# First FFN product moved ahead of the preceding tile's second product, with the programs of VectorE, ScalarE and the DMA queue reordered to match

**Trace summary.** One profiled execution on the slowest core, in us unless ns is written; L12 is line 12 of the kernel. 1 busy time (PEld: TensorE's weight loads), 2 busy tenths in 40 slices (PEclk: granted clock), 3 DMA queues, 4 the chain that ended last, 5 costly groups with the idle time before them and its releaser, 6 DMA issues.

```text
span 803.0 us, 12617 instructions
## 1 busy us (share of the span) xinstructions
PE 598.6 (75%) x4378; PEld 432.0 (54%) x4378; DVE 636.2 (79%) x1159; ACT 398.1 (50%) x661; POOL 359.5 (45%) x302
## 2 busy tenths in 40 slices
PE   0215759888788896886977978987977977977443
PEld 0213747666574674755846657755745745745211
DVE  6993895797897987989789789879778769778851
ACT  0536443354464454644545446555555555564442
POOL 3486737655656576566565665212213113112200
PEclk9998779899999999999999999999988988998865
DMA  6920105121212202212122022122112112021022
GB/s 241 414 104 27 36 5 181 25 60 27 46 42 46 60 26 46 57 31 56 26 51 67 26 47 55 46 46 60 27 36 57 27 35 57 26 38 42 14 39 44
DMA packets 85315, 48.04 MB, mean 60 GB/s; under 512 B 73780, under 2 KB 75188, under 8 KB 84380
## 3 DMA queue, kind: packets, MB, share of 16 engines
q1 hardware_dynamic: 84844, 44.40, 21.1%
q10 hardware_dynamic: 432, 3.15, 1.1%
HBM read 24.07 MB, written 10.96 MB: 44 GB/s over the span
## 4 chain that ended last, share of the span: by engine, by line
DVE 46%; PE 22%; issue 10%; ACT 5%; DMA 4%; POOL 1%; DVEq 1%; POOLq 0%; ACTq 0%; SPq 0%
PE bank L1006 9%; DVE arena L834 7%; PE bank L1020 7%; DVE arena L844 6%; DVE small L846 6%; DMA arena<-arena 4%; PE bank L922 3%; PE bank L1039 2%; DVE attn_work L765 2%; DVE arena L797 2%; DVE small L789 2%; DVE arena L861 2%; DVE attn_work L761 2%; DVE arena L783 2%; ACT arena L556 2%
## 5 line engine op out<-in xcount | busy, mean ns | idle before, releaser
L992 PEld LDWEIGHTS bank<-xT,wqkv_sb 128*128 128x128 f32 x2016 | 230.8, 192 | 9.7 <-issue 9.6
L992 PE MATMUL bank<-xT,wqkv_sb 128*128 128x128 f32 x2016 | 232.8, 276 | 0.0
L405 POOL TENSOR_TENSOR small<-small 128x1 f32<-128x1 f32 x63 | 75.7, 1201 | 292.2 <-DVE small L838 164.6
L1006 PE MATMUL bank<-w2T,arena 128*128 128x512 bf16 x336 | 105.5, 472 | 75.9 <-DMA arena<-arena 75.9
L521 ACT ACTIVATE arena<-arena 128x512 f32<-128x512 f32 x84 | 53.0, 630 | 154.7 <-DVE arena L822 152.4
L822 DVE SCALAR_TENSOR_TENSOR arena<-bank,small,arena 128x512 f32<-128x512 f32 x84 | 61.8, 747 | 77.3 <-PE bank L1020 75.7
L1006 PEld LDWEIGHTS bank<-w2T,arena 128*128 128x128 bf16 x336 | 36.8, 118 | 124.6 <-issue 86.3
L1020 PE MATMUL bank<-w1T,arena 128*128 128x512 bf16 x336 | 91.9, 423 | 13.8 <-DMA arena<-arena 13.8
L1065 PE MATMUL bank<-wout_sb,arena 128*128 128x512 f32 x168 | 77.0, 601 | 1.8 <-DVE arena L861 1.8
L834 DVE SCALAR_TENSOR_TENSOR arena<-arena,small 128x512 f32<-128x512 f32 x84 | 59.9, 764 | 21.6 <-ACT arena L546 21.6
L1020 PEld LDWEIGHTS bank<-w1T,arena 128*128 128x128 bf16 x336 | 36.8, 110 | 62.3 <-issue 21.6
(11 more groups left out here) (143 smaller groups left out, 1010.4 us busy)
## 6 DMA issues: line engine op xcount, KB each, us to landing
arena<-in_L_ffn_w_dram SPq DMA_DIRECT2D x2, 4096.0 KB, 22.0
h_sb<-token_rows SPq DMA_DIRECT2D x21, 256.0 KB
out_dram<-arena SPq DMA_DIRECT2D x20, 256.0 KB
token_rows<-kst SPq DMA_DIRECT2D x16, 256.0 KB, 2.6
wqkv_sb<-in_L_attn_w_qkv_dram SPq DMA_DIRECT2D x1, 3072.0 KB, 24.6
token_rows<-in_txt_dram SPq DMA_DIRECT2D x1, 1232.0 KB
w1T<-in_x_dram SPq DMA_DIRECT2D x1, 1024.0 KB, 5.7
wout_sb<-in_L_attn_w_out_dram SPq DMA_DIRECT2D x1, 1024.0 KB, 19.1
```

Source lines behind the costliest of these rows:

```text
L405: nc.gpsimd.tensor_tensor(dst, ve, neg_half, ALU.pow).then_inc(dst_sem, 1)
L992: ins = nc.tensor.matmul(bank[:, f * P:(f + 1) * P], wqkv_sb[:, k, w0 + f * P:w0 + (f + 1) * P], xT[:, k, :], start=(k == 0), stop=(k == D ...
L1006: ins = nc.tensor.matmul(ps_o[:, :], yqT[:, f, :], w2T[:, f, :], start=(f == 0), stop=(f == FC - 1))
```

**Old kernel.**

| | before |
| --- | --- |
| median of 3 runs | 807.04 us (804.53 to 812.67) |
| profiled execution, its own time | 804.75 us |
| its span in the trace | 803.0 us |
| granted TensorE clock, mean | 0.909 |
| DVE busy (VectorE) | 636.2 us, 79% |
| PE busy (TensorE matmul) | 598.6 us, 75% |
| ACT busy (ScalarE) | 398.1 us, 50% |
| POOL busy (GpSimd) | 359.5 us, 45% |

**Computes.**

```python
h = concat([ssm_rows(x), txt], axis=1)               # (8, 333, 512)
# attention, 16 heads of 32, decay scan along the sequence
q, k, v = split(layernorm(h) @ w_qkv, 3)
q, k = elu(q) + 1, elu(k) + 1
kv   = decay_scan(k * v)                             # s_t = decay * s_(t-1) + x_t
ksum = decay_scan(k)
den  = clip(sum(q * ksum, axis=-1), 1e-6)            # per head
h = h + (q * kv / den) @ w_out
# feed-forward, 512 -> 2048 -> 512, activations quantised per row, weights ternary
def bitlinear(x, w, b):
    scale = 127 / clip(max(abs(x)), 1e-5)
    return clip(round(x * scale), -128, 127) / scale @ ternary(w).T + b
f = layernorm(gelu(bitlinear(layernorm(h), w1, b1))) # gamma, beta
h = h + bitlinear(f, w2, b2)
```

**Modification.** On TensorE, all four groups of the first product of tile s now stand ahead of the second product of tile s-1; the transposes that spread the denominators stand between the two halves of the second product; and the k product, which was split around the attention's output product, now follows it whole. On the DMA queue the transpose of `xqT` goes ahead of the first half of `yqT`. On VectorE the quantisation before the first product (`quantise1`) goes ahead of the one before the second (`quantise3`), whose multiply-add is now `affine3`; the scan of k*v is split off and follows the last bias addition; the mean is split off from `norm3`; `norm1_apply` follows `divide`. On ScalarE the four gelus are together, with the spreading of the denominators after them and the evacuation of `xT` after the squares. `den_all` shares its buffer with `xn`.

```diff
--- before.py
+++ after.py
@@ -74,6 +74,7 @@
         h_sb = sb("h_sb", [P, 2, D])
         xn = sb("xn", [P, D])
         xT = sb("xT", [P, DC, P])
+        den_all = xn
         attn_work = sb("attn_work", [P, 7 * D])
         eqk = attn_work[:, 0:2 * D].rearrange("p (a n) -> p a n", a=2)
         qs = attn_work[:, 2 * D:3 * D]
@@ -101,7 +102,6 @@
         square_out = arena[:, 1, 3 * FF + D:3 * FF + 3 * D].bitcast(bf16)
         z3b = square_out
         z1b = arena[:, 1, 3 * FF + 3 * D:3 * FF + 7 * D // 2].bitcast(bf16)
-        den_all = arena[:, 1, 3 * FF + 3 * D:3 * FF + 4 * D]
 
 
         early = w1T[:, :, :].rearrange("p a n -> p (a n)").bitcast(f32)
@@ -291,11 +291,10 @@
                 sp.dma_start_transpose(xqT, z1b).then_inc(xqT_ready, 16)
 
             def step(s, half, rows):
+                if has(s, 0):
+                    transpose_z1(s)
                 if has(s, -1):
                     transpose_z3(s - 1, 0)
-                if has(s, 0):
-                    transpose_z1(s)
-                if has(s, -1):
                     transpose_z3(s - 1, 1)
                 if has(s, 3):
 
@@ -525,19 +524,15 @@
                 if rows:
                     rows_out(s + K_LEAD)
                 if has(s, 0):
-                    gelu(s, half, (0, 1))
-                if has(s, 2):
-                    xT_out(s + 2)
+                    gelu(s, half, range(FG))
                 if has(s, 1):
 
                     act.wait_ge(dinv_ready, s + 2)
-                    wait_reuse(act, spread_done, s + 1)
+                    act.wait_ge(xn_T, s + 2)
                     nc.scalar.activation(den_all[:, :].rearrange("p (h d) -> p h d", h=HEADS),
                                          den_inv.unsqueeze(2).to_broadcast([P, HEADS, D // HEADS]), ACT.Copy
                                          ).then_inc(den_all_ready, 1)
                 if has(s, 0):
-                    gelu(s, half, (2, 3))
-
                     act.wait_ge(mean3_ready, s + 1)
                     if has(s, -1):
                         for g in range(2):
@@ -546,6 +541,8 @@
                         nc.scalar.activation(square_out[:, 512 * j:512 * j + 512],
                                              ff[half][:, 512 * j:512 * j + 512], ACT.Square, bias=neg_mean3,
                                              accum_out=squares3[:, j:j + 1]).then_inc(squared3, 1)
+                if has(s, 2):
+                    xT_out(s + 2)
                 if has(s, 2):
                     exps(s + 2)
                 if has(s, 0):
@@ -734,19 +731,28 @@
                 dve.wait_ge(rstd1_ready, t + 1)
                 if not is_static(t) or t > 0:
                     dve.wait_ge(xn_T, t)
+                    wait_reuse(dve, spread_done, t)
                 V.tensor_scalar(xn[:, :], h_sb[:, half, :], mean1[:, 0:1], rstd1, SUB, MULT
                                 ).then_inc(xn_ready, 1)
 
+            def feature_map(t, i):
+
+                dve.wait_ge(exps_ready, 4 * t + 4 - 2 * i)
+                V.scalar_tensor_tensor(kx[:, 1, :] if i else eqk[:, 0, :], eqk[:, i, :], 1.0, (ps_k if i else ps_q)[:, :],
+                                       MIN, ADD).then_inc(phi_ready, 1)
+
+            def scan_of(t, a):
+                dve.wait_ge(carried, 2 * t + 2)
+                V.tensor_tensor_scan(scan[:, a, :], decay_pattern[:, :], kx[:, a, :], 0.0, MULT, ADD
+                                     ).then_inc(scanned, 1)
+
             def feature_maps(t):
-
-                for n, i in enumerate((1, 0)):
-                    dve.wait_ge(exps_ready, 4 * t + 2 * n + 2)
-                    V.scalar_tensor_tensor(kx[:, 1, :] if i else eqk[:, 0, :], eqk[:, i, :], 1.0, (ps_k if i else ps_q)[:, :],
-                                           MIN, ADD).then_inc(phi_ready, 1)
+                feature_map(t, 1)
 
                 dve.wait_ge(qkv_done, 3 * t + 3)
                 dve.wait_ge(phi_ready, 2 * t + 1)
                 V.tensor_tensor(kx[:, 0, :], kx[:, 1, :], ps_v[:, :], MULT).then_inc(kv_ready, 1)
+                feature_map(t, 0)
 
                 state = scan.rearrange("p a (k c t) -> p a k c t", k=DC, c=BATCH)
                 first = kx.rearrange("p a (k c t) -> p a k c t", k=DC, c=BATCH)
@@ -760,10 +766,7 @@
                     dve.wait_ge(carry_ready, 2 * t + 1 + a)
                     V.tensor_tensor(first[:, a, :, :, 0], first[:, a, :, :, 0], carry[:, a], ADD
                                     ).then_inc(carried, 1)
-                for a in (1, 0):
-                    dve.wait_ge(carried, 2 * t + 2)
-                    V.tensor_tensor_scan(scan[:, a, :], decay_pattern[:, :], kx[:, a, :], 0.0, MULT, ADD
-                                         ).then_inc(scanned, 1)
+                scan_of(t, 1)
                 dve.wait_ge(phi_ready, 2 * t + 2)
                 dve.wait_ge(scanned, 2 * t + 1)
                 V.tensor_tensor(qs, eqk[:, 0, :], scan[:, 1, :], MULT).then_inc(qs_ready, 1)
@@ -822,11 +825,13 @@
                     V.scalar_tensor_tensor(ff[half][:, 512 * j:512 * j + 512], ps_f[j % 2][:, :], r1,
                                            b1_bc[:, 512 * j:512 * j + 512], MULT, ADD).then_inc(gpre_ready, 1)
 
-            def norm3(t, half):
+            def mean3(t):
                 dve.wait_ge(gelu_ready, 4 * t + 4)
                 V.tensor_reduce(sum3, sums3, AX.X, ADD).then_inc(sum3_ready, 1)
                 dve.wait_ge(sum3_ready, t + 1)
                 V.tensor_scalar(neg_mean3, sum3, -1.0 / FF, None, MULT).then_inc(mean3_ready, 1)
+
+            def norm3(t, half):
                 dve.wait_ge(mean3_ready, t + 1)
                 for j in range(FG):
                     part = ff[half][:, 512 * j:512 * j + 512]
@@ -837,11 +842,14 @@
                 dve.wait_ge(square3_ready, t + 1)
                 V.tensor_scalar(ve3, square3, 1.0 / FF, LN_EPS, MULT, ADD).then_inc(ve3_ready, 1)
 
-            def quantise3(t, half):
+            def affine3(t, half):
                 y = ff[half]
                 dve.wait_ge(rstd3_ready, t + 1)
                 dve.wait_ge(yg_ready, 4 * t + 4)
                 V.scalar_tensor_tensor(y, y, rstd3, beta_bc, MULT, ADD).then_inc(y_ready, 1)
+
+            def quantise3(t, half):
+                y = ff[half]
                 dve.wait_ge(y_ready, t + 1)
                 V.tensor_reduce(amx3, y, AX.X, MAX, apply_absolute_value=True).then_inc(amx3_ready, 1)
                 dve.wait_ge(amx3_ready, t + 1)
@@ -866,8 +874,6 @@
                     norm1(s + 2, half)
                 if has(s, 1):
                     feature_maps(s + 1)
-                if has(s, 2):
-                    norm1_apply(s + 2, half)
                 if has(s, 0):
                     bias1(s, half, (0, 1))
                 if has(s, 1):
@@ -875,20 +881,25 @@
                 if has(s, 0):
                     bias1(s, half, (2, 3))
                 if has(s, 1):
+                    scan_of(s + 1, 0)
+                if has(s, 0):
+                    mean3(s)
+                if has(s, 1):
                     divide(s + 1)
-                last = is_static(s) and s == TILES - 1
-                if has(s, -1) and not last:
+                if has(s, 2):
+                    norm1_apply(s + 2, half)
+                if has(s, -1):
                     residual2(s - 1, 1 - half)
                 if has(s, 0):
                     norm3(s, half)
-                if last:
-                    residual2(s - 1, 1 - half)
                 if has(s, 1):
                     residual1(s + 1, 1 - half)
                 if has(s, 0):
-                    quantise3(s, half)
+                    affine3(s, half)
                 if has(s, 1):
                     quantise1(s + 1, 1 - half)
+                if has(s, 0):
+                    quantise3(s, half)
 
             ternary(w1_raw, 0)
             dve.wait_ge(first_operands, 1)
@@ -1026,9 +1037,6 @@
                 if rows:
                     rows_mm(s + K_LEAD, 1 - half)
 
-                last = is_static(s) and s == TILES - 1
-                if has(s, -1) and not last:
-                    second_product(s, (0, 1))
                 if has(s, 0):
                     first_product(s, (0, 1))
                 if has(s, 1):
@@ -1039,25 +1047,24 @@
                         ins = nc.tensor.matmul(ps_k[:, 0:HEADS], qs[:, k * P:(k + 1) * P], head_sum[:, k, :],
                                                start=(k == 0), stop=(k == DC - 1))
                     ins.then_inc(den_done, 1)
-                if has(s, -1) and not last:
+                if has(s, 0):
+                    first_product(s, (2, 3))
+                if has(s, -1):
+                    second_product(s, (0, 1))
+                if has(s, 1):
+
+                    pe.wait_ge(den_all_ready, s + 2)
+                    pe.wait_ge(exps_ready, 4 * (s + 1) + 4)
+                    for k in range(DC):
+                        ins = T(ps_q[:, k * P:(k + 1) * P], den_all[:, k * P:(k + 1) * P])
```

(39 more changed lines are left out.)

**Outcome.** The kernel now needs 6.6% more time.

The changed kernel takes 860.87 us (median of 10 runs, 856.06 to 863.26) against 811.62 us for the kernel before on the same chip (10 runs, 801.97 to 820.78): the ratio is 1.066, with a 95% interval of 1.062 to 1.071. The ratio leaves out the runs that fell into a slower state of the core (three of the ten before, all above 814 us; the other seven have a median of 807.04 us, so that the loss is 53.8 us). It is slower by 6.6%; the forecast was 772 us. The profiled executions have spans of 860.2 and 803.0 us, so the traces have 57 us to explain.

What follows compares the result with a forecast made beforehand. VectorE was taken to bound the pipeline; its waits falling from 4.3 to 4.9 us to 2.6 us would gain 1.7 to 2.3 us in 20 steps, 34 to 46 us, less some for collisions: 772 us, range 756 to 793 us.

Steps and rivals of the forecast that it cites:

- no VectorE work is added: On VectorE in the pipeline: the change neither adds nor removes work; a step holds about 25 us of it.
- collisions with GpSimd: Across the pipeline: an unstated amount taken off the gain of 34 to 46 us for collisions not seen, giving 772 us.
- The waits of VectorE: In each of 20 pipeline steps: VectorE's waits fall from 4.3 to 4.9 us to 2.6 us.
- The waits for the third and fourth bias additions: On VectorE, at the first product's later groups: new waits of about 0.4 us a step.
- The mechanism of the gain: First product first, its operand quantised earlier: about 8 us of VectorE work hides the 3.56 us DMA; gain 1.7 to 2.3 us a step.
- The long wait ahead of the first bias addition: VectorE's wait for the first product: 32.5 us over about ten steps, to go as the DMA is hidden.
- the one for the squares: VectorE's wait for the squares, 10.3 us over about ten steps: to be filled by the residual addition.
- The other new waits that were forecast: On VectorE, per step: about 1.2 us at the division for GpSimd, 0.8 us for the output product, 0.2 us for the residual.
- The way named for ending slower: TensorE becomes the bound, waiting 2 us more a step behind the whole k, q and v product: some 822 us.

**Why the prediction was wrong.**

**The main cause.** The prediction said that no VectorE work is added, and took off only a few microseconds for collisions with GpSimd. That term was mis-sized, and it accounts for most of the loss. With the scan of k*v behind the bias additions, GpSimd waits 9.55 us for it in an early step instead of 3.20 us (the prediction put the scan 4 us later). Of the six GpSimd products behind that wait, the last four now run beside VectorE's four multiplications by gamma, in the normalisation of the feed-forward block; of the three that follow, the last meets the scaling in `quantise1`. In the ten steps in which GpSimd still makes rows, VectorE's work grew by 3.9 us a step. The multiplications rose from 2.87 to 5.67 us a step and the scaling from 0.49 to 1.30 us, 3.6 us of unchanged instructions that take longer, and these steps grew by 4.8 us each: 48 of the 57 us between the traces. With GpSimd's row work left out of both kernels, an early step of the changed one is only 0.52 us longer, and the whole kernel 15.8 us instead of 54. With the late scan put alone into the kernel before, an early step grew by 4.0 us, 3.0 us of it in the multiplications.

The Trainium skill, "SBUF — State Buffer", section "SBUF: two separate sides", says that VectorE and GpSimd share one pair of ports as a lock held for a whole instruction, and that VectorE contends for it with instructions in a two-port mode or with two SBUF inputs. The trace agrees: the multiplications have two such inputs and doubled from 0.75 us in the late steps to 1.47 us in the early ones; in the kernel before, the one-input reduction over 2,048 columns took 2.29 us beside GpSimd's products and without them. The scaling has one such input and stretched too; no run here shows whether it is in a two-port mode.

**The waits of VectorE, forecast to fall to 2.6 us a step.** They were counted as 4.3 to 4.9 us before. They measured 4.1 us before and 4.9 us after in the early steps, 5.1 and 5.3 us in the eight late ones, which have no row work. The upper figure of 4.9 us took one wait of 3.8 us for the first product as that of every early step; their mean is 3.0 us. Nor are the collisions alone to blame: without GpSimd's row work an early step waits 4.0 us with the change and 3.6 us without it, so that the reorder gained nothing there either.

**The waits for the third and fourth bias additions, put at 0.4 us.** This term was mis-sized too: in a late step they are 2.2 us, and 2.9 us with the wait for the denominators. The prediction had no term for TensorE's clock. But moving the first product ahead leaves TensorE idle, for 3.5 to 7.4 us in nearly every step, until VectorE has the product for the denominators, and behind that idle time the clock is granted at 0.50, at 1.2 GHz: 1.88 us where it was 1.07 us, 3.57 us where it was 1.89 us. Before, a slow stretch came too, but it fell mostly on the second product, which VectorE needs late. With extra products in that gap the kernel took 821.4 instead of 860.9 us. Not every gap cost this: in the early steps of the kernel before, the denominator products followed idle times of 2.0 to 3.7 us and still took 1.06 us. In the early steps the low clock itself follows from the collisions: without GpSimd's row work the gap is 1.4 to 2.0 us and the products behind it run at full clock. In the late steps the gap is 3.5 to 4.1 us with or without that work; it is longer by about the 2.08 us a step of TensorE's own products for the rows, which have ended by then.

**The mechanism of the gain** was right in the late steps, at full clock only. The long wait ahead of the first bias addition and the one for the squares did go. With TensorE kept busy by the extra products a late step took 28.07 us against 29.73 us before, 1.7 us less, the lower end of the 1.7 to 2.3 us forecast. In the changed kernel as it is, the low clock takes this back, and the late steps are 0.36 us longer than before.

**The other new waits that were forecast** came out nearly as priced: the division 1.2 us for GpSimd (1.2 us forecast), the output product 0.95 us in late steps (0.8 us), the residual 0.2 us (0.2 us). One was missed: `quantise1` comes directly behind the multiply-add and waits 0.44 us for GpSimd's root.

**The way named for ending slower** was not the one. It was that TensorE would become the bound because the whole q, k, v product stands ahead of the next first product, for some 822 us (the 2 us a step named for it would give 812 us in 20 steps). The 96 matmuls took 10.88 us, as priced, but TensorE had 3.5 us and more to spare in nearly every step, and lost time by being idle.

**What stays open.** The two costs overlap: moving the scan up gave 15 us, keeping TensorE busy 39 us, both together no more than the second alone, since other waits and other collisions take what the multiplications give back. How the 57 us divide between them is therefore settled only as far as the runs without GpSimd's work go. Leaving out that work also shortens GpSimd's own program, so those runs alone do not part slower VectorE instructions from later GpSimd results; the durations of the unchanged instructions do. A version with GpSimd's products placed elsewhere was not tried, and the 3.4 us lost ahead of the first residual were not followed up.

**What to carry to other kernels.**

When an instruction moves later, follow the engine that waits for it: everything behind it in that engine's program moves too, and it has to be laid against what the neighbours that share a port do at the new time. An idle gap moved to a new place on TensorE can bring the half clock there, so price what follows the gap at 1.2 GHz too and ask who waits for it. Steps with and without a side job (here the row work) are different stages, and need one sum each.

**What was unexpected of the hardware.**

Unchanged VectorE instructions of 128x512 took two to nearly three times as long beside a stream of GpSimd products: 0.75 to 1.47 us for the multiplication of two SBUF operands, 0.49 to 1.30 us for the scaling of one. GpSimd's products stretched only from 1.06 to 1.27 us to at most 1.53 us. In the kernel before, the two additions of the scan's carry, 128x32 each, took 0.33 us together in late steps and 2.07 us in the early ones. Leaving out GpSimd's row work shortened even that kernel's trace by 56 us (803.0 to 746.5 us), though GpSimd is idle for more than half of the span.
